# A four-stage transformer block: seam work moved into the neighbouring stages

## The diff under test

Each operation is kept. Setup: the small inputs of the rotation and batch 0 are loaded first, the other loads wait for batch 0, and the centring, transposing and scaling of the state-space weights stand inside attention's batch 0. Attention to experts, and state space to experts: normalization, gate and transposed rows of the first group, and its first hidden product, stand in the last batch of the stage before; the gate there works in SBUF and in other PSUM banks. Experts to state space: `m_first` puts the preparation of batch 0 beside experts `p` of the last two groups. Tiles that the two stages now use at once have other places in `AF`. The same functions, now under the names `e_...` and `m_...`, are called from both stages.

The core of the diff (the waits and functions that are only renamed or moved are left out):

```diff
 # storage
-        at[:] = [7 * S, 0]
+        at[:] = [0, 0]
         wi = part(0, [6, D])
...
-        fxn = part(0, [G4, D])
-        fxf = part(0, [GT])
+        fxn = xn[:, 0:G4, :]
+        fxf = xTf[:, 0:GT]
...
+        def norm_bank(b):
+            return 6 if isinstance(b, int) and b == 0 else 1
+        def conv_bank(b, hf):
+            return 7 if isinstance(b, int) and b == 0 and hf == 0 else 0
...
 # sync
-            sp_.dma_start(mk[:], masks).then_inc(s["ld_m"], 16)
-            for n, src in ((R_SC, scale), (R_GB, gate_b), (R_D, D_skip), (R_DB, dt_bias), (R_AL, A_log)):
...
+            sp_.dma_start(row[0:1, R_SC:R_SC + 1], scale.rearrange("(a n) -> a n", a=1)).then_inc(s["ld_s"], 16)
             sp_.dma_start(row[0:1, R_BI:R_BI + 1], bias).then_inc(s["ld_s"], 16)
...
                 sp_.dma_start(rr[n::2], pairs).then_inc(s["ld_s"], 16)
-            for b in range(B):
+            sp_.dma_start(X[:, 0:T, :], x_dram[0]).then_inc(s["ld_x"], 16)
+            for n, src in ((R_GB, gate_b), (R_D, D_skip), (R_DB, dt_bias), (R_AL, A_log)):
...
+            for b in range(1, B):
+                sp_.wait_ge(s["ld_x"], 16 * b)
...
+                if b == 0:
+                    sp_.wait_ge(s["f_w"], NG * NX - NX)
...
             for g in range(NG):
+                if g < 2:
+                    sp_.wait_ge(s["m_L"], (B - 1 + g) * T)
                 shares_to_all(1, g, g % 2)
...
 # scalar
+            act.dma_start(mk[:], masks).then_inc(s["ld_m"], 16)
+            act.wait_ge(s["ld_x"], 16)
             act.dma_start(wi, W_in[0:6 * P].rearrange("(k p) d -> p k d", p=P)).then_inc(s["ld_w"], 16)
...
             queries(0)
+            scaled_weights()
             values(0)
...
+            def m_first(n_after, p):
+                if n_after == 1:
+                    if p in (1, 2):
+                        m_rows_norm(0, p - 1)
+                    if p in (4, 5):
+                        m_rows_both(0, p - 4, 0)
+                    if p in (6, 7):
+                        m_rows_norm(1, p - 6)
+                    if p == 8:
+                        m_last_tap(0, 0, 0)
+                else:
+                    if p == 0:
+                        m_softplus_exp(0)
+                    if p == 3:
+                        m_conv_silu(0, 0, 0)
+                        m_last_tap(0, 0, 1)
+                    if p == 5:
+                        m_decays(0, 0)
+                    if p == 6:
+                        m_decay_rows(0)
+                    if p == 8:
+                        m_conv_silu(0, 0, 1)
...
 # tensor
+            def m_first(n_after, p):
+                if n_after == 1:
+                    if p == 3:
+                        pe.wait_ge(s["f_xh"], NG)
+                        pe.wait_ge(s["m_pad"], 4)
+                        m_rows_t2(0, 0)
+                    if p == 5:
+                        m_rows_t2(0, 1)
+                    if p == 7:
+                        pe.wait_ge(s["f_cw"], NG)
+                        m_project(0, 0, 0, 0)
+                        m_steps(0, 0)
+                else:
+                    if p == 4:
+                        m_project(0, 0, 1, 0)
+                        m_sums(0, 0)
+                    if p == 6:
+                        m_decay_t(0)
...
 # tensor, attend(b, last)
+                    if last and t == 4:
+                        pe.wait_ge(s["a_oc"], b * T + 2)
+                        e_gate(0, PS[:, 7, P:])
+                    if last and t == 6:
+                        pe.wait_ge(s["f_lg"], 1)
                     if t >= 1:
                         weigh(b, t - 1)
+                    elif isinstance(b, int) and b == 0:
+                        scaled_weights_t()
+                    if last and t == 3:
+                        pe.wait_ge(s["a_ptc"], b * T + t + 1)
+                        e_rows_t(0, 5)
                 if not last:
                     queries(b + 1)
+                else:
+                    pe.wait_ge(s["su_w"], 6)
+                    e_hidden(0, -3, 0)
                 weigh(b, T - 1)
...
 # tensor, experts(k)
-                if k == 0:
-                    pe.wait_ge(s["su_w"], 6)
-                    pe.wait_ge(s["a_x"], 2 * B)
+                if k == 0:
+                    e_gate_t(g0 + 0, 0, 3)
+                    pe.wait_ge(s["a_oc"], B * T)
                 else:
                     pe.wait_ge(s["m_x"], NT)
-                rows_t(g0 + 0)
-                gate(g0 + 0)
-                rows_t(g0 + 1)
-                hidden(g0 + 0, -3, 0)
-                gate_t(g0 + 0, 0)
-                gate(g0 + 1)
-                hidden(g0 + 0, -2, 0)
-                hidden(g0 + 0, -1, 0)
+                e_rows_t(g0 + 1)
+                pe.wait_ge(s["f_ctc"], 2 * g0 + 2)
+                e_hidden(g0 + 0, -2, 0)
+                pe.wait_ge(s["su_fin"], k + 2)
+                e_gate(g0 + 1)
+                e_hidden(g0 + 0, -1, 0)
...
-            pe.wait_ge(s["f_x"], NG)
...
-            pe.wait_ge(s["m_pad"], 4)
-            rows_t2(0, 0)
-            rows_t2(0, 1)
-            steps(0, 0)
-            project(0, 0, 0, 0)
             rows_in(0, 0, 0)
-            project(0, 0, 1, 0)
-            sums(0, 0)
-            decay_t(0)
+            e_back(NG - 1, False)
             front(0, 0)
+            pe.wait_ge(s["m_dc"], 1)
+            pe.wait_ge(s["f_x"], NG)
...
 # tensor, sequence(b, par, first) of the state space
+                    if last and t == 2:
+                        e_rows_t(NG, 1)
+                    if last and t == 3:
+                        pe.wait_ge(s["f_xh"], NG + 1)
+                        e_gate(NG, PS[:, 1])
+                    if last and t == T - 1:
+                        e_gate_t(NG, 0, 0)
...
                 if last:
+                    pe.wait_ge(s["f_ctc"], 2 * NG + 2)
+                    e_hidden(NG, -3, 0)
                     turn(b * T + T - 1, T - 1)
...
 # vector
+            def m_first(n_after, p):
+                if n_after == 1:
...
+                    if p in (0, 1):
+                        m_norm_half(0, p)
+                    if p in (1, 2):
+                        m_norm_half_3(0, p - 1)
+                    if p in (4, 5):
+                        m_norm_half(1, p - 4)
+                    if p in (5, 6):
+                        m_norm_half_3(1, p - 5)
+                    if p == 8:
+                        m_softplus(0, 0, 0, 2)
+                else:
+                    if p in (0, 1, 2):
+                        m_tap(0, 0, 0, p)
+                    if p in (1, 2, 3):
+                        m_softplus(0, 0, 5 * p - 3, 5 * p + 2)
+                    if p in (5, 6, 7):
+                        m_tap(0, 0, 1, p - 5)
...
 # vector, the beginning
+            rows_lo(0, "a")
+            weights_centred()
+            queries_lo(0)
+            row_max(0, 0)
+            weights_kept()
+            row_max(0, 1)
```

More of the change, by code:

```diff
@@ L3 @@
 from contextlib import ExitStack
-N_W = 19
+N_W = 8
+N_F = 11
+N_T = 6
+N_S = 4
 N_TPC = 8
@@ L413, in group @@
[L413 to L425, removed]
@@ new lines, in e_rows, with e_rows_t @@
+            def e_rows(k, g):
+                act.wait_ge(s["f_nm"], g + 1)
+                reached(act, s["f_tr"], g)
+                for t in range(G4):
+                    act.activation(fxn[:, t, :], X[:, (g - k * NG) * G4 + t, :], ACT.Identity, bias=fnm[:, t:t + 1],
+                                   scale=frs[:, t:t + 1]).then_inc(s["f_xn"], 1)
+            def e_rows_t(g, bank=6):
+                act.wait_ge(s["f_tr"], g + 1)
+                reached(act, s["f_gl"], g)
+                reached(act, s["f_xl"], g)
+                act.activation(fxf, PS[:, bank, :], ACT.Copy).then_inc(s["f_xf"], 1)
@@ new lines, in e_group @@
+            def e_group(k, g, par, first, n_after, beside=None):
+                for p in range(NX):
+                    if p == 0 and not first:
+                        e_summed(g - 1)
+                    if p + 1 < NX or n_after > 0:
+                        e_high(g, p, par)
+                    if p == 2 and n_after > 1:
+                        e_rows(k, g + 2)
+                    if p == 3 and n_after > 0:
+                        e_gate_t(g + 1)
+                    if p == 4 and n_after > 1:
+                        e_rows_t(g + 2)
+                    if p == 6 and n_after > 1:
+                        e_rows_high(g + 2, par)
+                    if p == 7 and n_after > 1:
+                        e_gate(g + 2)
+                    if p + 3 < NX or n_after > 0:
+                        e_silu(g, p, par)
+                    if beside is not None:
+                        beside(n_after, p)
+                if n_after == 0:
+                    e_summed(g)
@@ L537, in _ @@
[L537 to L541, removed]
+                act.dma_start(b2f[n * R3:n * R3 + NE, :], rb2).then_inc(s["ld_f"], 16)
```

(176 more changed lines are left out.)

1077 lines of the change are left out of this document (519 added, 558 removed).

## The program it belongs to

```python
x = x + attn_a(layernorm(x))      # per batch: q, k, v are x rotated in pairs of columns;
                                  # softmax((2 + 2 q.k) / scale + bias) @ v, rows then normalized
x = x + ffn(layernorm(x))         # shared expert + 8 experts weighted by the top 2 of a softmax gate
                                  # each: silu(x @ w1a + b1a) * (x @ w1b + b1b) @ w2 + b2
x = x + attn_b(layernorm(x))      # state space: projections, causal convolution over 4 rows, silu,
                                  # h = h * decay + dt * x * B;  y = h.C + D * x, gated, normed, projected
x = x + ffn(layernorm(x))
```

## The kernel as it stood

| | before |
|---|---|
| time, median of 3 runs | 1604.18 us (1602.01 to 1605.13) |
| profiled execution: time, span | 1605.83 us, 1604.0 us |
| TensorE (PE) busy | 1463.1 us, 91% |
| VectorE (DVE) busy | 1128.0 us, 70% |
| ScalarE (ACT) busy | 905.3 us, 56% |
| GpSimd (POOL) busy | 750.8 us, 47% |
| PE busy tenths in 40 slices | `2999999979999999996899999999997999999998` |

### Its profile

How to read it: one execution, slowest core, us unless ns; L and a number is a source line. 1 busy time by engine, 2 the same in 40 slices (tenths; PEclk the granted TensorE clock), 3 DMA queues, 4 the chain that set the end, 5 groups by cost and what they waited for, 6 DMA issues and landing times. The chain is left out here.

```text
span 1604.0 us, 28542 instructions
## 1 busy us (share of the span) xinstructions
PE 1463.1 (91%) x7834; PEld 1209.6 (75%) x7834; DVE 1128.0 (70%) x3200; ACT 905.3 (56%) x1773; POOL 750.8 (47%) x802
## 2 busy tenths in 40 slices
PE   2999999979999999996899999999997999999998
PEld 1888888877777777774787887887885777777776
DVE  3677676757777777765476777677675777777775
ACT  1555555546666766664454554455434666666675
POOL 1030110015666666662345455455554666666665
PEclk8999999988999999997799999999998999999999
DMA  5000000003312321230111011011101322332232
GB/s 166 5 1 0 0 0 0 0 1 106 106 60 99 106 103 56 105 106 1 54 54 54 1 54 53 1 54 54 54 1 54 113 83 100 115 119 73 105 119 73
DMA packets 42264, 96.44 MB, mean 60 GB/s; under 512 B 4500, under 2 KB 24395, under 8 KB 41163
## 3 DMA queue, kind: packets, MB, share of 16 engines
q1 hardware_dynamic: 38108, 93.21, 16.7%
q10 hardware_dynamic: 4078, 2.33, 0.5%
HBM read 90.68 MB, written 4.85 MB: 60 GB/s over the span
## 5 line engine op out<-in xcount | busy, mean ns | idle before, releaser
L405 POOL TENSOR_TENSOR kl<-AF,kh 128x512 fp32r<-128x512 f32 x288 | 371.2, 1289 | 219.8 <-ACT kh L645 219.8
L1476 DVE SCALAR_TENSOR_TENSOR PS<-PS,b1n,AF 128x512 f32<-128x512 f32 x256 | 194.1, 758 | 111.6 <-ACT AF L636 107.3
L636 ACT ACTIVATE AF<-PS,b1n 128x512 f32<-128x512 f32 x288 | 197.2, 685 | 102.2 <-PE PS L279 102.1
L277 PE MATMUL PS<-AR,w1h 128*128 128x512 f32 x576 | 236.0, 410 | 14.6 <-DVE AF L1491 14.3
L279 PE MATMUL PS<-AR,w1l 128*128 128x512 f32 x576 | 229.5, 398 | 0.0
L278 PE MATMUL PS<-AR,w1h 128*128 128x512 f32 x576 | 228.7, 397 | 0.0
L645 ACT ACTIVATE kh<-AF 128x512 fp32r<-128x512 f32 x288 | 181.3, 630 | 51.8 <-PE PS L279 44.8
L1491 DVE TENSOR_TENSOR AF<-PS,AF 128x512 f32<-128x512 f32 x256 | 176.9, 691 | 13.0 <-DMA AF<-cw_rows 2.4
L277 PEld LDWEIGHTS PS<-AR,w1h 128*128 128x128 f32 x576 | 109.6, 190 | 61.8 <-DVE AF L1491 37.5
L1090 PE MATMUL PS<-wt,AF 128*128 128x256 f32 x512 | 139.5, 421 | 0.0
L279 PEld LDWEIGHTS PS<-AR,w1l 128*128 128x128 f32 x576 | 109.5, 190 | 26.1
(11 more groups left out here) (250 smaller groups left out, 3146.7 us busy)
## 6 DMA issues: line engine op xcount, KB each, us to landing
AF<-cw_rows SPq DMA_DIRECT2D x128, 512.0 KB, 5.4
AF<-decay_rows SPq DMA_DIRECT2D x8, 2048.0 KB, 7.0
X<-in_L_attn_a_Q_dram SPq DMA_DIRECT2D x8, 512.0 KB, 3.7
out_dram<-X SPq DMA_DIRECT2D x16, 256.0 KB, 2.3
AF<-in_L_ffn_rw_dram ACTq DMA_DIRECT2D x1, 1024.0 KB
AF<-in_L_ffn_rw_dram ACTq DMA_DIRECT2D x1, 512.0 KB
cw_rows<-cwT SPq DMA_DIRECT2D x32, 16.0 KB
AF<-in_L_attn_b_W_in_dram ACTq DMA_DIRECT2D x1, 384.0 KB
```

The costliest lines, as they stand in the source:

```text
L277: pe.matmul(dst, ah, bh, start=start, stop=False)
L405: pool.tensor_tensor(gl[:, o, :], gw[:, p % 3, :], fp(gh[:, o, :]), ALU.subtract).then_inc(s["f_lo"], 1)
L636: act.activation(sil[:, o, :], PS[:, 2 * o, :], ACT.Silu, bias=b1[:, ORD[p], 0:1]).then_inc(s["f_s"], 1)
L1476: m = dve.scalar_tensor_tensor(gw[:, 0, :] if p == 0 else h, h, b1[:, ORD[p], 1:2], sil[:, o, :], ALU.add, ALU.mult)
```

## Forecast, written ahead of the run

TensorE was taken as busy for 91% of the span, idle almost only at stage handovers. Savings of 13, 15, 11 and 24 us at four places sum to 63 us, giving 1541 us, range 1520 to 1564.

## Measured

The kernel now needs 2.8% less time.

The changed kernel takes 1557.99 us (median of 4 runs, 1556.93 to 1560.46) against 1603.92 us before (1602.01 to 1605.13, now with a fourth run): 0.9717 of the time, with an interval of 0.97 to 0.9734, or 46 us less. The profiled execution took 1556.93 us, its span is 1555.1 us, 48.9 us less than before.

A forecast was written before the change was run, and what follows sets the result against it.

The forecast's parts named there:

- The start: Kernel start: only loading, normalizing, transposing and projecting remain before the first scores, at about 25 us; 13 us less.
- Into the first experts: Attention to experts: normalization, gate and first hidden product move into the preceding batch, which grows about 3 us; 15 us less.
- Into the second experts: State space to second experts: normalization, gate and first hidden product move into the preceding batch, growing about 3 us; 11 us less.
- Into the state space: Experts to state space: preparation moves into the last two expert groups; chunk about 9 us after their end; 24 us less.
- The 6 us of the forecast: Last two expert groups before the state space: together 6 us longer with the preparation put in.
- The way to end slower that was named: Expert groups and last batches: in-order inserted operations hold them up longer than the seams give back; 1616 us; slower 0.03.

## Afterwards

### Why the prediction was right in direction and range, and short in one term

The forecast was 1541 us (1520 to 1564); it is 1557.99. The main cause of the gain is the one that was forecast: TensorE no longer runs dry at the start and at three changes of stage. The profiled span fell by 48.9 us: 14.2 at the start, 14.0 into the first experts, 12.1 into the state space, 9.0 into the second experts (the sum is 0.4 us off, spread over the stages). Forecast were 13, 15, 24 and 11, so 12 of the 14 us that this sum lacks are missing into the state space.

Only 26.9 of the 48.9 us are idle time of TensorE that is gone. The other 22.0 are busy time, with the same number of products at a mean granted clock of 0.985 in place of 0.959 (fewer products ran at 1.2 GHz, the lower of TensorE's two levels, in place of 2.4). In the kernel before, the windows in which TensorE waited for the next stage also had the low clock (0.56 into the first experts, 0.66 into the state space, 0.70 into the second experts). The forecast took these windows whole, so it held this part without naming it.

- **The start: right.** The first scores were put at about 25 us, and came at 24.50 in place of 38.73. The state-space weights, prepared beside batch 0, cost nothing net: from its first scores to those of batch 1 it took 40.2 us, and 40.3 before. Inside it the step from the third tile's scores to the fourth's grew from 3.4 to 5.3 us, and the two steps ahead of it, which had begun at the half clock, shrank from 8.0 to 6.0.
- **Into the first experts: right, with one term missing.** About 9 us between the last attention product and the first output product were forecast, and 8.4 measured; 3 us of growth of the last attention batch, and 3.3 measured (first scores to last product, 36.1 to 39.4 us). Not forecast was the first expert group, 24.7 us in place of 23.1.
- **Into the second experts: nearly right.** The gap fell from 22.9 to 6.1 us, more than forecast. But the state space before it grew by 6.0 us from its third chunk on, not 3, and 5.8 of these lie in its last batch (42.6 to 48.4 us), where the next stage's work was put. The first expert group grew by 1.7. What holds the last batch up was not tried.
- **Into the state space: this step failed.** The prediction said that VectorE and ScalarE "have room because no further group is prepared", and put the growth of the last two expert groups at 6 us. They grew by 25.2 us: group 14 (the last but one, counted from 0) from 20.0 to 34.5, and the way from there, through group 15, to the last expert product from 16.7 to 27.4. The gap itself fell as forecast, 40.0 to 7.7 us. Another 5.0 us came from the first two chunks of the state space; no term of the forecast stood for them, so the sum was helped there by luck. In all, 32.3 us of gap less 25.2 of growth and with these 5.0 make the 12.1.

There was room on these two: VectorE was busy for 21.7 of group 14's 34.5 us, ScalarE for 20.1 (and GpSimd for 16.7). Room was the wrong question, for two reasons. TensorE, which was not asked, had none: before the change it was busy for 20.00 of group 14's 20.00 us. The larger part was waiting. Each engine works its program in order, and an inserted operation that waits holds up the experts' operations behind it. The preparation makes a round trip (VectorE's variance, GpSimd's root, VectorE's mean, ScalarE's scaling), and each step stood in the same expert slot as the step that it waits for, or one slot later. GpSimd waited 3.06 us and ScalarE 4.50 us with expert work ready behind them, and TensorE waited for GpSimd four times (1.63, 0.71, 2.06 and 2.89 us). With these operations reading constants, all of them still there, group 14 took 26.3 us. With the statistics placed one group ahead of the scalings, and all work kept in the kernel though some of it outside group 14, that group took 23.6 us, its neighbours 1.7 us more, and the kernel 1552.12. So waits in order, and not the amount of work, are shown to be the cause of about half of group 14's growth: 8.2 of 14.5 us, of which up to 1.6 hang on the clock, since the same group took 32.9 us in another run with a granted clock of 1.00 in place of 0.95.

In group 15 TensorE waits 3.24 us ahead of its expert products for VectorE's softplus chain, a row of small operations that gives the state space its step sizes. With TensorE's sums reading a constant mask instead, the stretch took 24.7 us in place of 27.4. Making VectorE's six convolution taps there narrow took 2.6 us of load away and gave 0.5 us, less than two traces of the same program can differ by: the taps' load was not the cause. With both the constants and the mask the kernel took 1549.57 us. Some 14 us of growth are left, 9.1 of them TensorE's own busy time on the products put in. The 6 us of the forecast, for which it gives no working, were too few for that alone.

As a whole, the overlap at this seam, placed as it was, was worth almost nothing: with the preparation run after the groups, in one piece, the way from group 14 to the first chunk took 70.7 us against 69.6 with it inside, and the kernel 1560.75 us against 1557.99 with overlapping intervals. With the statistics a group ahead it took 59.5 us (and group 13 0.8 more), so it was the placing that failed, not the idea. What the seam did give was there without the overlap: 6.1 us of gap, and 5.0 us in the first two chunks, which ran at the full granted clock (1.00 in place of 0.73). Some 7.7 of these 11 us are busy time of TensorE (68.0 in place of 75.7). Why the clock was back by then was not isolated.

The way to end slower that was named, inserted operations that hold up the groups in order, is in part what happened at this seam: with the added products it cost 25.2 us, not enough to turn the sum.

### What to carry to other kernels

When work of the next stage is put beside the current one, count not only the free time of each engine (that of the busiest first) but also the slots between each producer and its consumer: an engine in order that meets a wait stops its own stage too. A chain over three engines needs each step some slots behind the one before; here the same work lengthened the last three expert groups by 25.2 us with each step at most a slot behind the one before, and by 16.0 us with the statistics a group ahead of the scalings. The gap that closes is only half of the reading; measure the stage that took the work as well.

### What the runs showed of the hardware

Short VectorE operations were stretched while GpSimd worked. In group 15 of the changed kernel (timeline):

```profile
712.75 1.29 POOL L385 TENSOR_TENSOR kl<-AF,kh 128x512 fp32r<-128x512 f32 x1 [0.43 <-ACT kh L673]
...
713.18 0.92 DVE L1358 TENSOR_TENSOR sp<-sp 128x32 f32<-128x32 f32 x1
714.13 0.19 DVE L1360 TENSOR_TENSOR sp<-sp 128x32 f32<-128x32 f32 x1
```

Two operations of one shape take 0.92 and 0.19 us; the first ends at 714.10, just after GpSimd's at 714.04. Another of the chain took 1.14 us (to 721.19, GpSimd's ending at 721.15). With the taps made narrow two operations of the chain took 1.32 and 1.17 us, again to the end of a GpSimd operation: so part of the time that the taps gave back was lost again. The Trainium skill, "SBUF — State Buffer", section "Who interferes with whom", says that a VectorE instruction with two SBUF inputs contends with a GpSimd instruction that reads SBUF, over a shared pair of ports that is "an exclusive lock"; the trace agrees, 0.92 against 0.19 us.

Putting an exponent between the experts' silus costs ScalarE a table load each way. In the changed kernel:

```profile
706.39 1.28 ACT L565 ACT_TABLE_LOAD   x1
707.69 0.23 ACT L565 ACTIVATE sp<-sp 128x32 f32<-128x32 f32 x1
...
708.46 1.28 ACT L664 ACT_TABLE_LOAD   x1
```

The load takes 1.28 us, and the exponent starts 0.02 us after it. The Trainium skill, "ScalarE: Activation LUTs", section "What ACT_TABLE_LOAD costs", gives 1283 ns for the load and about 1380 ns more for a drain. The load agrees; of the drain this trace shows nothing, the operation before the load having ended at 706.38.
